# A transformer block on eight cores: the input is loaded once as f32 and cast to bf16 on ScalarE

### Which function is being tuned?

```python
def _L0_attn_ref(x, Wq, Wk, Wv, Wo, bo, rel_emb):      # 16 heads of 64
    q, k, v = heads(x @ Wq), heads(x @ Wk), heads(x @ Wv)
    scores = einsum('bhqd,bhkd->bhqk', q, k) * rel_emb[clip(|i - j|, 0, 16)]
    attn = softmax(where(causal, -inf, scores) / sqrt(64))
    return merge(attn @ v) @ Wo + bo

def reference(...):
    x = _layernorm(x + _L0_attn_ref(x, ...))            # dense attention, residual on the same x
    x = _layernorm(x + _L0_ffn_ref(x, ...))             # two layers: local attention, gated MLP
    return x                                            # x: (8, 2048, 1024) f32
```

### What was edited?

The four cast loads of the input leave GpSimd's queue. SyncE's queue, ahead of its small tables, now loads each block of 512 tokens as f32 in two transfers: channel tiles 0 to 5 to their place in `XT`, tiles 6 and 7 to a free part of `POOL` (their place in `XT` holds values). ScalarE casts each block to bf16 tile by tile, 32 casts of 128x512, and TensorE waits in each q granule for the two tiles that it reads. Of the later residual load only tiles 6 and 7 (2 MB) remain.

```diff
@@ tensor_dense
-        if gr.kind == "q" and gr.part == 0:
-            e.wait_ge(*(k.s.ld_x0, k.s.ld_x1, k.s.ld_x2, k.s.ld_x3)[gr.b].at())
-            if gr.b == 0:
+        if gr.kind == "q":
+            if gr.b == gr.part == 0:
                 e.wait_ge(*k.s.ld_w0.at(0))
+            e.wait_ge(*k.s.xc.at(gr.b, 2 * gr.part + 1))
@@ dense_views
+    v.X67 = k.POOL[:, 16384:32768].bitcast(F32).rearrange("p (a t) -> p a t", a=2)
@@ scalar_dense
     v = dense_views(k)
+    for b, ld in enumerate((k.s.ld_x0, k.s.ld_x1, k.s.ld_x2, k.s.ld_x3)):
+        e.wait_ge(*ld.at())
+        for a in range(8):
+            src = v.X67[:, a - 6, 512 * b:512 * b + 512] if a >= 6 else k.XT[:, a, 1 + 512 * b:513 + 512 * b]
+            e.copy(v.X[:, a, 512 * b:512 * b + 512], src).then_inc(*k.s.xc.tick(b, a))
     scalar_root(k, e, v, 0)
@@ gpsimd_dense
     gpsimd_weights(k, e, v, 0)
-    for b, ld in enumerate((k.s.ld_x0, k.s.ld_x1, k.s.ld_x2, k.s.ld_x3)):
-        e.dma_start(out=v.X[:, :, 512 * b:512 * b + 512],
-                    in_=k.xT.rearrange("(a p) t -> p a t", p=128)[:, :, 512 * b:512 * b + 512]
-                    ).then_inc(*ld.tick())
-        if b == 0:
-            gpsimd_values(k, e, v, 0)
+    gpsimd_values(k, e, v, 0)
@@ sync_dense
     v = dense_views(k)
+    xv = k.xT.rearrange("(a p) t -> p a t", p=128)
+    for b, ld in enumerate((k.s.ld_x0, k.s.ld_x1, k.s.ld_x2, k.s.ld_x3)):
+        e.dma_start(out=k.XT[:, 0:6, 1 + 512 * b:513 + 512 * b],
+                    in_=xv[:, 0:6, 512 * b:512 * b + 512]).then_inc(*ld.tick("first"))
+        e.dma_start(out=v.X67[:, :, 512 * b:512 * b + 512],
+                    in_=xv[:, 6:8, 512 * b:512 * b + 512]).then_inc(*ld.tick())
     e.dma_start(out=v.rel, in_=k.relH).then_inc(*k.s.ld_tbl.tick())
...
-    xv = k.xT.rearrange("(a p) t -> p a t", p=128)
-    e.wait_ge(*k.s.ctxd.at(NU - 1))
-    for a in range(0, 8, 2):
-        if a == 6:
-            e.wait_ge(*k.s.ctxd.at(6 * NU - 1))
-        e.dma_start(out=k.XT[:, a:a + 2, 1:S + 1], in_=xv[:, a:a + 2, :]
-                    ).then_inc(*(k.s.ld_x.tick() if a == 6 else k.s.ld_x.tick(a)))
+    e.wait_ge(*k.s.ctxd.at(6 * NU - 1))
+    e.dma_start(out=k.XT[:, 6:8, 1:S + 1], in_=xv[:, 6:8, :]).then_inc(*k.s.ld_x.tick())
```

More of the change, by code:

```diff
@@ L150 @@
 COMPUTE_SIGNALS = (
-    "init", "nw", "grp", "taken", "sqd", "rb", "prod", "bias_ln", "bias_e", "biasd",
+    "xc", "init", "nw", "grp", "taken", "sqd", "rb", "prod", "bias_ln", "bias_e", "biasd",
     "score", "near", "prob", "tri", "ctxd", "ctxc", "ctxt", "inv", "normd", "dve",
@@ L954, in vector_dense @@
         if n == 7 * NU + 3:
-            e.wait_ge(*k.s.ld_x.at())
+            for ld in (k.s.ld_x0, k.s.ld_x1, k.s.ld_x2, k.s.ld_x3, k.s.ld_x):
+                e.wait_ge(*ld.at())
 def vector_near(k, e, v, n):
```

### What does the profiler show before the change?

One profiled execution on the slowest core, in us unless ns is written; L12 is line 12 of the kernel. 1 busy time (PEld: TensorE's weight loads), 2 busy tenths in 40 slices (PEclk: granted clock), 3 DMA queues, 4 the chain that ended last, 5 costly groups with the idle time before them and its releaser, 6 DMA issues.

```text
span 2162.7 us, 30845 instructions; the slowest of 8 cores (2153.8 to 2162.7 us)
## 1 busy us (share of the span) xinstructions
PE 1922.3 (89%) x10184; PEld 779.2 (36%) x10184; DVE 944.6 (44%) x1373; ACT 989.3 (46%) x1307; POOL 682.9 (32%) x765
## 2 busy tenths in 40 slices
PE   5899999988977877699999999888777999999994
PEld 3233333322322322244444444323223444444441
DVE  2555555544565677634212221245674341134213
ACT  0666666775356667463211121366674531222222
POOL 3334334331256667400000000276663011001101
PEclk9999999999978989799999999999998999999997
DMA  8141010101430110144544445310002448446942
GB/s 123 20 127 21 11 20 11 40 10 31 81 94 22 59 59 1 30 68 69 89 77 68 78 78 90 77 40 21 20 1 40 74 74 160 73 88 118 173 79 78
DMA packets 42873, 134.95 MB, mean 62 GB/s; under 512 B 5856, under 2 KB 10080, under 8 KB 40928
## 3 DMA queue, kind: packets, MB, share of 16 engines
q0 software_dynamic: 28496, 98.68, 27.3%
q1 hardware_dynamic: 14224, 34.30, 4.8%
HBM read 206.46 MB, written 16.78 MB: 103 GB/s over the span
## 4 chain that ended last, share of the span: by engine, by line
PE 75%; DVE 9%; issue 7%; ACT 4%; DMA 3%; POOL 2%; DVEq 0%; ACTq 0%; POOLq 0%
PE PS L877 14%; PE PS L865 13%; PE PS L866 13%; PE PS L728 5%; PE PS L670 4%; PE PS L771 4%; PE PS L706 3%; PE PS L790 2%; PE PS L777 2%; PE PS L676 2%; DMA HF<-xT 2%; PE PS L836 2%; PE PS L683 2%; PE PS L796 1%; DVE PS L1068 1%
## 5 line engine op out<-in xcount | busy, mean ns | idle before, releaser
L865 PE MATMUL PS<-HF,POOL 128*128 128x512 bf16 x1344 | 509.4, 379 | 2.3 <-DVE XT L1093 2.3
L866 PE MATMUL PS<-HF,POOL 128*128 128x512 bf16 x1344 | 508.7, 378 | 0.0
L1213 DVE SCALAR_TENSOR_TENSOR POOL<-PS,SMALL,POOL 128x512 bf16<-128x512 f32 (+1 forms) x176 | 132.1, 750 | 418.7 <-ACT POOL L1451 418.4
L1451 ACT ACTIVATE POOL<-PS,SMALL 128x512 f32<-128x512 f32 (+1 forms) x176 | 120.9, 687 | 400.0 <-PE PS L866 391.6
L877 PE MATMUL PS<-POOL 128*128 128x512 bf16 x1344 | 295.6, 379 | 2.6 <-DMA POOL<-w2P 2.6
L1275 ACT ACTIVATE SQT<-PS,DS 128x1024 bf16<-128x1024 f32 (+1 forms) x231 | 251.5, 1120 | 93.7 <-DVE PS L966 52.3
L1690 POOL DMA_DIRECT2D POOL<-w1P x88 | 47.0, 534 | 570.1 <-PE PS L866 517.2
L865 PEld LDWEIGHTS PS<-HF,POOL 128*128 128x128 bf16 x1344 | 130.2, 97 | 163.9 <-issue 3.7
L866 PEld LDWEIGHTS PS<-HF,POOL 128*128 128x128 bf16 x1344 | 130.9, 97 | 159.3
L877 PEld LDWEIGHTS PS<-POOL 128*128 128x128 bf16 x1344 | 129.2, 98 | 161.0 <-issue 9.4
L966 DVE TENSOR_TENSOR PS<-PS,RS 128x768 f32<-128x768 f32 (+1 forms) x120 | 130.2, 1085 | 116.5 <-PE PS L706 114.5
(11 more groups left out here) (165 smaller groups left out, 2669.7 us busy)
## 6 DMA issues: line engine op xcount, KB each, us to landing
POOL<-w1P POOLq DMA_DIRECT2D x88, 512.0 KB, 5.1
POOL<-w2P POOLq DMA_DIRECT2D x32, 704.0 KB, 6.5
XT<-xT SPq DMA_DIRECT2D x4, 2048.0 KB, 14.0
POOL<-CSH SPq DMA_DIRECT2D x16, 512.0 KB, 3.8
x1spill<-XT SPq DMA_DIRECT2D x4, 2048.0 KB, 9.1
XT<-x1spill POOLq DMA_DIRECT2D x16, 512.0 KB, 11.0
outT<-XT SPq DMA_DIRECT2D x8, 1024.0 KB, 5.7
POOL<-wqkD POOLq DMA_DIRECT2D x8, 512.0 KB, 5.3
```

Source lines behind the costliest of these rows:

```text
L865: e.matmul(a, w[:, c, 0, :], rhs, start=c == 0, stop=c == 7)
L866: mm = e.matmul(g, w[:, c, 1, :], rhs, start=c == 0, stop=c == 7)
L1213: e.scalar_tensor_tensor(k.MC[rows, kk, 512 * half:512 * half + 512], ffn_bank(k, th, i, 0)[0:aw], lnp(k, l, "b1a")[0:aw, kk:kk + 1], gelu ...
L1451: e.activation(gelu_slot(k, i)[0:aw], gate, AF.Gelu, bias=lnp(k, l, "b1g")[lo:lo + aw, i // 2:i // 2 + 1]).then_inc(*k.s.gelu.tick(l, th, i))
```

### How long did it take before?

| | |
|---|---|
| time, median of 3 runs | 2164.04 us (2163.96 to 2164.45) |
| the profiled execution's own time | 2164.23 us |
| its span, slowest core (core 1) | 2162.7 us (cores: 2153.8 to 2162.7) |
| busy TensorE / VectorE / ScalarE / GpSimd | 89% / 44% / 46% / 32% |
| chain that ended last, by engine | PE 75%, DVE 9%, issue 7%, ACT 4%, DMA 3%, POOL 2% |
| chain, share of `DMA HF<-xT` | 2% |
| DMA traffic | 134.95 MB, HBM read 206.46 MB |

### Faster or slower?

Run time stayed within half a per cent, up by 0.33%.

| | before | after |
|---|---|---|
| time, median of 7 runs | 2163.96 us | 2171.57 us |
| ratio after to before | | 1.0033, 95% interval 1.0022 to 1.0044 |
| spans of the 8 cores in the profiled execution | 2153.8 to 2162.7, mean 2158.1 us | 2155.5 to 2169.7, mean 2164.9 us |
| DMA traffic | 134.95 MB, HBM read 206.46 MB | 132.85 MB, HBM read 200.17 MB |

A forecast was written before the change was run, and what follows sets the result against it. The input's arrival was taken to pace the first 56 us: an earlier TensorE start less casts gave 7 us at best, the last block capped it at 5.5 to 6.5; taking 6 gave 2158.0 us, range 2153.5 to 2163.0.

The forecast's parts named there:

- everything behind the first part should move up unchanged: All work after the first 56 us (q, k, v projections of pass 0) would start earlier by the gain, otherwise the same.
- the gain of the first part: In the first 56 us, where TensorE projects q, k and v of pass 0, 6 us would be saved.
- The first block landed at 12 to 14 us: At the start, the input's first block was estimated to land then, at the f32 transfers' rate shared with pass 0 weights.
- 7 us gained at best: First 56 us: TensorE starts near 14.5 us instead of 20.8, loses 1.5 to casts, keeps about 1 of 2.3 later waits.
- Casts delay the first matmul by 1.3 us: At the start, ScalarE's first pair of casts, at 610 ns each, would hold back TensorE's first matmul by 1.3 us.
- The last block at 36 to 38 us and its q at 42 to 43 us: Fourth input block's landing plus 4.9 us of casts; q ended near 48.5 us before, so the gain is 5.5 to 6.5.
- The dropped 6 MB residual load: After 125 us, this load ran while TensorE was busy, so dropping it was given no gain.
- The strongest counter-case: At the start, 2 KB rows at 200 GB/s: last block at 46 us, tables after 50, first exps wait; about 2168 us.

### Why was the prediction wrong?

The prediction was 2158.0 us, 6 us faster; measured were 7.6 us more by the medians (2171.57 against 2163.96 us). The main cause is one that it did not consider at all. The change adds 36 instructions to ScalarE, 12 to TensorE and 4 to VectorE and takes 4 from GpSimd. VectorE, ScalarE and GpSimd each pause about 0.3 us once every 128 instructions, and these pauses now fall at other operations of the local layers. The step that failed worst is therefore "everything behind the first part should move up unchanged": over the 8 cores the rest took 2099.4 us instead of 2093.6. The kernel before with only its instructions moved to the changed kernel's positions, by redundant waits in idle time and with its loads and casts untouched, took 2171.07 us against 2165.75 beside it, and its mean core 5.7 us more. With 128 added waits on each of three engines, which leave every position modulo 128 as it was, it took 1.0006 times as long, within noise. In the other direction the evidence is weaker. The changed kernel with the positions of ScalarE, VectorE and GpSimd put back had a mean core of 2159.9 us, 0.9 above the kernel before (2.1 with one disturbed die of four cores counted in), but its slowest core stayed 5 us above (2169.17 against 2164.22 us). The second step that failed is the gain of the first part: 6 us were forecast there and none came. It was 1.0 us longer, which is within its scatter between executions.

How 0.3 us become several is seen in the last 93 us of the first local layer. There TensorE waits often, and its granted clock falls from 1.0 to 0.5 three or four times. With the new positions the same matmuls had 41.0 us at the lower level instead of 34.1 and took 96.3 instead of 92.6 us on one core, 2.65 us more on the mean core. In the stretch from 1563 us on, four cores had 23.9 us at the lower level instead of 17.1 and took 136.8 us instead of 134.1; the other four took 134.1 us as before. The stretch from 1762 us on lost 1.1 us on the mean core. There the extra time lies on three cores that have some of it at the lower level, two of them behind a longer wait for weights, so the pauses are not shown to be its start. In the dense attention, where the mean clock is 1.0, the new positions changed nothing (395.35 and 395.36 us). That the clock carries the loss is read from the traces; why a stretch of waits is granted one pattern or the other, and that a single pause tips it, was not tried. Of the engines, ScalarE's 36 instructions alone cost the mean core 2.0 us, VectorE's 4 alone 0.5, GpSimd's alone 0.0; the rest needs several together or comes from TensorE's 12, which were never moved alone.

The points of the forecast one by one:

- The first block landed at 12 to 14 us: it was complete at 19.8 us on the slowest core. The rate was taken from 2 MB transfers of the later residual load, which had the DMA engines nearly to themselves; three of them took 23 us (125.5 to 148.5 us), not the 20 reckoned with. At the start the weights' cast loads share the engines: with the values' weights held back until the first block was there, it was complete at 16.25 us. That gained nothing in the end, since the first part then waited for those weights and for the later blocks. This suggests that the first part is bound by all that has to be moved in its first 45 us, not by the order; one run alone speaks for it.
- "7 us gained at best": by the prediction's own terms it is 6.1 (20.8 less 14.5, less 1.5 for casts, plus 1.3 of the later waits). The slip changes little, since the forecast went by the last block.
- Casts delay the first matmul by 1.3 us: the delay was 2.6 us. ScalarE's first operation brings a table load of 1.28 us, which the prediction left out. The kernel before paid the same 1.28 us at 57.5 us, between the last projection and the first exp, where it now is gone (the stretch up to the first exps is 1.37 us shorter). The sum over both places is near zero. The Trainium skill, page "ScalarE: Activation LUTs", section "What ACT_TABLE_LOAD costs", gives 1283 ns for the load itself, and the trace agrees; the drain of 1.38 us that it adds does not show here, since the casts start 1.30 us after the load's start.
- The last block at 36 to 38 us and its q at 42 to 43 us: it was complete at 44.8 us, and its casts took until 49.1 us. Before, the fourth block landed at the same time (44.0 us on the mean core, 43.9 after), when the third block's projections still ran. So the last block comes no faster by the new path and has 4.3 us of casts behind it. TensorE made up for part of it on the second and third blocks, which came 2.9 and 2.5 us sooner. Net, the first part came out 1.0 us longer instead of 6 us shorter.
- The dropped 6 MB residual load was given nothing, and that was right: the stretch beside which it ran is the same to 0.01 us.
- The strongest counter-case named was late small tables and slow 2 KB rows, 2168 us. That its time is near is luck: its mechanism is half right and cost at most 1 us. The fourth block did land at 44.8 us, near its 46, but the tables (landed by 44.5 us) and GX (46.8 us) were there in time: no wait for them stands in the chain.

The Trainium skill, page "Runtime: NRT & Kernel Launch", section "Instruction fetch mechanics", says that engines fetch instructions in blocks ahead of use and that this is hidden behind the pace of issue. The traces of VectorE, ScalarE and GpSimd speak against the second half: they pause about 0.3 us per 128 instructions, and the pauses go with the loading of instructions. The three engines have 65 such places on a core and their instruction queue 66 packets; with 128 more instructions on each there are 68 and 69. Within 2 us behind 74% of the places such a packet starts, and behind only 7% of random moments. That the load causes the pause, and not only goes with it, was not tried.

### What carries over to other kernels?

In a kernel with many dependent waits and a TensorE clock that goes up and down, adding or removing a few dozen instructions can change the time by several us through their positions alone, as it did here by about 5 of 2166 us. A difference of 0.2 to 0.4% should not be put down to the loads or casts that were changed before a control has run: the old kernel with redundant waits in idle time that give the new positions, and one with 128 more, which keeps them. A load at the start is costed by all that the DMA engines must move up to that point, not by the rate of a lone transfer, and an engine's first operation is checked for a table load.

### What did the runs show of the hardware?

- VectorE, ScalarE and GpSimd pause once in 128 instructions, counted from number 0 at the start of each engine's stream in the trace: VectorE and ScalarE behind number 58 of each block, GpSimd behind number 63. Between two satisfied waits there it takes 0.42 us instead of 0.07 on VectorE, 0.33 to 0.36 instead of 0.055 on ScalarE and 0.35 to 0.41 instead of 0.06 to 0.1 on GpSimd; two of the pairs looked at, one on ScalarE and one on GpSimd, had no pause. TensorE's stream has no such regular pause: at every count modulo 128 some weight load starts 0.003 us behind the one before. In a row of 244 waits its longest steps were 0.28 and 0.18 us, where the usual one is 0.11.
- The length of a stretch with many waits goes with its time at TensorE's lower clock: 34.1 us of it went with 92.6 us and 41.0 with 96.3 for the same 400 weight loads, 17.1 with 134.1 and 23.9 with 136.8 for another 600.
- Issuing a transfer can block SyncE: on core 7 the fourth of the eight input transfers held its sequencer for 8.58 us, the fifth and sixth 4.07 and 5.28 us, so the third and fourth blocks were asked for only from 11 and 21 us on.
- 244 satisfied waits on TensorE held its first matmul up to 27.9 us, about 0.11 us each: padding isn't free on that engine, while 128 on VectorE (until 10.3 us) and 128 on ScalarE (until 8.4 us) fitted into their idle start.
